# First weights split by VectorE, gate loads moved in the queue, last tile stored in two parts

**Profiler page.** One profiled execution on the slowest core, in us unless ns is written; L12 is line 12 of the kernel. 1 busy time (PEld: TensorE's weight loads), 2 busy tenths in 40 slices (PEclk: granted clock), 3 DMA queues, 4 the chain that ended last, 5 costly groups with the idle time before them and its releaser, 6 DMA issues.

```text
span 2182.7 us, 34606 instructions
## 1 busy us (share of the span) xinstructions
PE 2157.2 (99%) x9504; PEld 1784.5 (82%) x9504; DVE 1493.0 (68%) x2622; ACT 1532.0 (70%) x2622; POOL 1394.3 (64%) x2055
## 2 busy tenths in 40 slices
PE   6999999999999999999999999999999999999998
PEld 5888888888888888888888888888888888888887
DVE  6666666666766666666676666666667666666666
ACT  6777677677777767766776776777677677777765
POOL 8766666666866666666686666666666666666662
PEclk9999999999999999999999999999999999999999
DMA  4111111111211111111121111111112111111110
GB/s 151 52 57 50 50 57 51 50 53 55 71 51 58 50 50 56 52 50 51 57 71 52 58 51 50 53 55 50 50 58 70 52 57 51 50 52 57 50 50 27
DMA packets 44171, 122.22 MB, mean 56 GB/s; under 512 B 4928, under 2 KB 4944, under 8 KB 44128
## 3 DMA queue, kind: packets, MB, share of 16 engines
q1 hardware_dynamic: 44064, 121.65, 18.3%
q0 software_dynamic: 64, 0.07, 0.1%
HBM read 117.51 MB, written 4.19 MB: 56 GB/s over the span
## 4 chain that ended last, share of the span: by engine, by line
PE 98%; DMA 0%; POOL 0%; ACT 0%; DVE 0%; issue 0%; SPq 0%; DVEq 0%; ACTq 0%
PE chain_ps L255 12%; PE down_ps L255 12%; PE chain_ps L257 12%; PE chain_ps L256 12%; PE down_ps L257 12%; PE down_ps L256 12%; PE p_ps L255 6%; PE p_ps L257 6%; PE p_ps L256 6%; PE p_up_ps L255 3%; PE p_up_ps L257 3%; PE p_up_ps L256 3%; DMA w_raw<-w 0%; POOL w_lo L183 0%; POOL w_raw L168 0%
## 5 line engine op out<-in xcount | busy, mean ns | idle before, releaser
L183 POOL TENSOR_TENSOR w_lo<-w_raw,w_hi 128x384 fp32r<-128x384 f32 x864 | 854.6, 1018 | 733.0 <-ACT w_hi L342 733.0
L168 POOL TENSOR_TENSOR w_raw<-w_raw 128x128 f32<-128x128 f32 x1152 | 509.6, 465 | 29.0 <-DMA w_raw<-w 6.4
L255 PE MATMUL chain_ps<-x_hi,w_hi 128*128 128x512 f32 x1152 | 449.1, 390 | 19.4 <-POOL w_lo L183 18.2
L342 ACT CAST w_hi<-w_raw 128x768 fp32r<-128x768 f32 x576 | 388.5, 675 | 86.9 <-PE down_ps L257 80.1
L255 PE MATMUL down_ps<-h_hi,w_hi 128*128 128x512 f32 x1152 | 448.3, 389 | 0.5 <-DVE h_lo L459 0.5
L256 PE MATMUL chain_ps<-x_lo,w_hi 128*128 128x512 f32 x1152 | 448.4, 389 | 0.0
L257 PE MATMUL chain_ps<-x_hi,w_lo 128*128 128x512 f32 x1152 | 448.4, 389 | 0.0
L257 PE MATMUL down_ps<-h_hi,w_lo 128*128 128x512 f32 x1152 | 448.1, 389 | 0.0
L256 PE MATMUL down_ps<-h_lo,w_hi 128*128 128x512 f32 x1152 | 448.1, 389 | 0.0
L363 ACT CAST h_hi<-p_up_ps 128x512 fp32r<-128x512 f32 x288 | 169.0, 587 | 307.0 <-DVE p_up_ps L451 307.0
L474 DVE TENSOR_TENSOR gate<-tap_p,p_up_ps 128x512 f32<-128x512 f32 x288 | 198.0, 687 | 248.6 <-PE p_up_ps L257 248.6
(11 more groups left out here) (46 smaller groups left out, 2852.6 us busy)
## 6 DMA issues: line engine op xcount, KB each, us to landing
w_raw<-w SPq DMA_DIRECT2D x288, 384.0 KB, 3.0
outT<-acc SPq DMA_DIRECT2D x8, 512.0 KB, 4.1
acc<-xT SPq DMA_DIRECT2D x6, 512.0 KB, 9.3
acc<-xT SPq DMA_DIRECT2D x4, 256.0 KB, 6.3
probs_sb<-probs POOLq DMA_DIRECT2D x1, 64.0 KB, 5.1
shared_sb<-shared_gate POOLq DMA_DIRECT2D x1, 8.0 KB, 6.3
```

The source lines that it names most:

```text
L168: nc.gpsimd.tensor_tensor(raw[:, cols(dst, dst)], raw[:, cols(a, a)], raw[:, cols(b, b)], op).then_inc(w_sums, 1)
L183: ins = nc.gpsimd.tensor_tensor(w_lo[:, s, c], w_raw[:, s, c], w_hi[:, s, c].bitcast(F32), ALU.subtract)
L255: nc.tensor.matmul(bank, w_hi[:, s, c], hi, start=start, stop=False, **on)
L342: nc.scalar.copy(w_hi[:, s, c], w_raw[:, s, c]).then_inc(w_hi_done, 1)
```

**Old kernel.**

| what | before |
|---|---|
| median of three runs | 2184.85 us |
| the profiled execution, and its span | 2184.52 us, 2182.7 us |
| busy: TensorE, ScalarE, VectorE, GpSimd | 2157.2, 1532.0, 1493.0, 1394.3 us |
| TensorE's longest wait | 18.2 us, for w_lo by GpSimd, at the start |
| TensorE's next three waits | 0.8, 0.5 and 0.4 us |
| one matmul of 128x512, in the first unit and later | 0.63 us, 0.39 us |
| an x difference: by VectorE while GpSimd idles, by GpSimd | 0.69 us, 1.30 us |
| the last two stores | issued from 2178.37 us on |

**Computes.**

```python
h = x                                     # (16, 256, 256) float32
g = jnp.einsum('bsd,edf->ebsf', h, Wg)    # 8 experts, f = 1024
u = jnp.einsum('bsd,edf->ebsf', h, Wu)
expert_outs = jnp.einsum('ebsf,efd->ebsd', silu(g) * u, Wd)
expert_output = jnp.einsum('be,ebsd->bsd', probs, expert_outs)
shared = jnp.einsum('bsf,fd->bsd', silu(h @ Sg) * (h @ Su), Sd)
out = x + (1 - sg) * expert_output + sg * shared      # sg: one gate of each batch row
```

**Modification.** VectorE, in place of GpSimd, makes the sums and the low parts of the first chunk's weights, in three pieces with a semaphore count each, and the first unit's products wait for their piece. The first chunk's weights come by two transfers. The four first x differences are written to the PSUM banks of the down sums, and x_sum is no longer used for them. The two gate loads are issued by SyncE behind the second weights, and the coefficients are made in the first unit, ahead of h1. For the last unit VectorE makes h0 ahead of the low part of h1. The last tile's addition and its store are in two halves, and the other tile is stored first.

```diff
+            def store_last(g):
+                sp.wait_ge(added[1], g + 1)
+                sp.dma_start(out[2 * g + 1], acc[:, 2 * g + 1]).then_inc(stored, 16)
+                sp.wait_ge(c0_added, 1)
+                sp.dma_start(out[2 * g, :, 0, :], acc[:, 2 * g, 0, :]).then_inc(stored, 16)
+                sp.wait_ge(added[0], g + 1)
+                sp.dma_start(out[2 * g, :, 1, :], acc[:, 2 * g, 1, :]).then_inc(stored, 16)
+
             def load_x(t, c):
                 sp.dma_start(acc[:, t, c, :], xT[t, :, c, :]).then_inc(x_loaded[t][c], 16)
 
+            blocks = A22 * P + P
             load_x(0, 0)
-            load_weights(0, 0)
+            sp.dma_start(w_raw[:, 0, 0:blocks], w[0, 0, :, 0:blocks]).then_inc(w_loaded[0], 16)
             load_x(1, 0)
             load_x(0, 1)
             load_x(1, 1)
-            for k in range(1, SLOTS):
+            sp.dma_start(w_raw[:, 0, blocks : RAW_FORMS * P], w[0, 0, :, blocks:]).then_inc(w0_rest_loaded, 16)
+            load_weights(0, 1)
+            sp.dma_start(shared_sb[:], shared_gate.partition_broadcast(P)).then_inc(shared_loaded, 16)
+            sp.dma_start(probs_sb[:], probs.partition_broadcast(P)).then_inc(probs_loaded, 16)
+            for k in range(2, SLOTS):
                 load_weights(0, k)
             for t in range(2, TILES):
                 sp.dma_start(acc[:, t], xT[t]).then_inc(pair_loaded[t // 2 - 1], 16)
             for g in range(GROUPS):
                 for k in range(SLOTS if g == 0 else 0, CHUNKS):
-                    sp.wait_ge(w_lo_done, g * PER + k - SLOTS + 1)
+                    if g == 0 and k == SLOTS:
+                        sp.wait_ge(w0_lo_done, 3)
+                    else:
+                        sp.wait_ge(w_lo_done, g * PER + k - SLOTS)
                     load_weights(0, k)
                 if g > 0:
                     store(g - 1)
                 with sp.Fori(1, EXPERTS) as e:
                     for k in range(CHUNKS):
-                        sp.wait_ge(w_lo_done, g * PER + e * CHUNKS + k - SLOTS + 1)
+                        sp.wait_ge(w_lo_done, g * PER + e * CHUNKS + k - SLOTS)
                         sp.dma_start(
                             w_raw[:, k % SLOTS, 0 : RAW_FORMS * P],
                             w[bass.ds(e, 1), k, :, :].rearrange("a p c -> (a p) c"),
                         ).then_inc(w_loaded[k % SLOTS], 16)
-            store(GROUPS - 1)
-            sp.wait_ge(stored, 16 * TILES)
+            store_last(GROUPS - 1)
+            sp.wait_ge(stored, 16 * (TILES + 1))
...
-                pool.wait_ge(w_sums, 4 * n + 1)
+                pool.wait_ge(w_sums, 4 * n - 3)
                 step(S2, S1, A11, ALU.subtract)
-                pool.wait_ge(w_sums, 4 * n + 3)
+                pool.wait_ge(w_sums, 4 * n - 1)
                 step(S4, A12, S2, ALU.subtract)
...
             def weight_lo(n, s):
-                pool.wait_ge(w_hi_done, 2 * (n + 1))
+                pool.wait_ge(w_hi_done, 2 * n)
...
-            pool.dma_start(probs_sb[:], probs.partition_broadcast(P)).then_inc(gates_loaded, 16)
-            pool.dma_start(shared_sb[:], shared_gate.partition_broadcast(P)).then_inc(gates_loaded, 16)
-            w_arrived(0, 1)
-            weight_sums(0, 0)
...
-                    weight_lo(n, k % SLOTS)
+                    if not isinstance(n, int) or n > 0:
+                        weight_lo(n, k % SLOTS)
...
+            def first_w(part):
+                pe.wait_ge(w0_lo_done, part + 1)
...
+                    if each and c == 0:
+                        last.then_inc(down_done[0], 1)
...
+                if opening:
+                    first_w(0)
+                else:
+                    pe.wait_ge(w_lo_done, n)
                 after(pe, h_lo_done[0], n - 1)
                 product(chain, s, A11, *x_of(g, B11, first), start=True, stop=True).then_inc(p1_done, 1)
                 after(pe, gate1_done, n)
+                if opening:
+                    first_w(1)
                 product(p53_ps[:], s, S1, *x_of(g, T1, first), start=True, stop=True).then_inc(p5_done, 1)
                 if not isinstance(n, int) or n > 1:
...
+                if opening:
+                    first_w(2)
...
-                    full = x_sum[:, src]
+                    full = x_sum[:, src] if g > 0 else down_ps[:, src // 2, src % 2, :]
...
+            def first_w_hi(first, last):
+                c = slice(first * P, (last + 1) * P)
+                nc.scalar.copy(w_hi[:, 0, c], w_raw[:, 0, c]).then_inc(w0_hi_done, 1)
+
             x_form_hi(0, B11)
-            weight_hi(0, 0, 0)
-            weight_hi(0, 0, 1)
-            for form in range(1, X_FORMS):
+            act.wait_ge(w_loaded[0], 16)
+            first_w_hi(A11, A12)
+            act.wait_ge(w0_sums, 4)
+            first_w_hi(S1, S4)
+            for form in (T1, B21, T2):
+                x_form_hi(0, form)
+            act.wait_ge(w0_rest_loaded, 16)
+            first_w_hi(S3, D1)
+            for form in (B22, T3, T4):
                 x_form_hi(0, form)
...
+                if isinstance(n, int) and n == 0:
+                    coefficients()
...
-                dve.wait_ge(gates_loaded, 32)
+                dve.wait_ge(shared_loaded, 16)
                 nc.vector.tensor_scalar(routed_part[:], shared_sb[:], -1.0, 1.0, ALU.mult, ALU.add).then_inc(coef_steps, 1)
                 nc.vector.tensor_copy(coef[:, ROUTED * BATCH :], shared_sb[:]).then_inc(coef_steps, 1)
-                dve.wait_ge(coef_steps, 2)
-                for e in range(ROUTED):
-                    nc.vector.tensor_tensor(coef[:, e * BATCH : (e + 1) * BATCH], probs_sb[:, :, e], routed_part[:], ALU.mult).then_inc(coef_steps, 1)
-                dve.wait_ge(coef_steps, 2 + ROUTED)
-
-            def first_x():
+                dve.wait_ge(probs_loaded, 16)
+                dve.wait_ge(coef_steps, 1)
+                nc.vector.tensor_tensor(
+                    coef[:, 0 : ROUTED * BATCH].rearrange("p (e b) -> p e b", b=BATCH),
+                    probs_sb[:].rearrange("p b e -> p e b"),
+                    routed_part[:].unsqueeze(1).to_broadcast([P, ROUTED, BATCH]),
+                    ALU.mult,
+                ).then_inc(coef_steps, 1)
+                dve.wait_ge(coef_steps, 3)
+
+            def first_forms():
 
                 x = [[acc[:, t, c, :] for t in range(2)] for c in range(DC)]
-
-                def lo(form, full):
+                sums = [down_ps[:, i // 2, i % 2, :] for i in range(4)]
+                full = {B11: x[0][0], T1: sums[0], B21: x[1][0], T2: sums[1], B22: x[1][1], T3: sums[2], T4: sums[3]}
+
+                def x_lo_of(form):
                     dve.wait_ge(x_hi_done, form + 1)
                     nc.vector.tensor_tensor(
-                        x_lo[:, 0, form], full, x_hi[:, 0, form].bitcast(F32), ALU.subtract
+                        x_lo[:, 0, form], full[form], x_hi[:, 0, form].bitcast(F32), ALU.subtract
                     ).then_inc(x_lo_done, 1)
 
+                def w_lo_of(first, last, parts):
+                    c = slice(first * P, (last + 1) * P)
+                    dve.wait_ge(w0_hi_done, parts)
+                    nc.vector.tensor_tensor(
+                        w_lo[:, 0, c], w_raw[:, 0, c], w_hi[:, 0, c].bitcast(F32), ALU.subtract
+                    ).then_inc(w0_lo_done, 1)
+
+                def w_sum(dst, a, b, op):
+                    d, a, b = (w_raw[:, 0, f * P : (f + 1) * P] for f in (dst, a, b))
+                    nc.vector.tensor_tensor(d, a, b, op).then_inc(w0_sums, 1)
+
+                def x_sum_of(i, a, b):
+                    nc.vector.tensor_tensor(sums[i], a, b, ALU.subtract).then_inc(x_sums, 1)
+
+                x_lo_of(B11)
+                dve.wait_ge(w_loaded[0], 16)
+                w_sum(S1, A21, A22, ALU.add)
+                w_sum(S3, A11, A21, ALU.subtract)
+                dve.wait_ge(w0_sums, 1)
+                w_sum(S2, S1, A11, ALU.subtract)
+                w_lo_of(A11, A12, 1)
+                dve.wait_ge(w0_sums, 3)
+                w_sum(S4, A12, S2, ALU.subtract)
                 dve.wait_ge(x_loaded[0][0], 16)
                 dve.wait_ge(x_loaded[1][0], 16)
-                nc.vector.tensor_tensor(x_sum[:, 0], x[0][1], x[0][0], ALU.subtract).then_inc(x_sums, 1)
-                lo(B11, x[0][0])
-                dve.wait_ge(x_loaded[0][1], 16)
+                x_sum_of(0, x[0][1], x[0][0])
+                w_lo_of(S1, S4, 2)
+                x_lo_of(T1)
                 dve.wait_ge(x_loaded[1][1], 16)
                 dve.wait_ge(x_sums, 1)
-                nc.vector.tensor_tensor(x_sum[:, 1], x[1][1], x_sum[:, 0], ALU.subtract).then_inc(x_sums, 1)
-                lo(T1, x_sum[:, 0])
-                nc.vector.tensor_tensor(x_sum[:, 2], x[1][1], x[0][1], ALU.subtract).then_inc(x_sums, 1)
-                lo(B21, x[1][0])
+                x_sum_of(1, x[1][1], sums[0])
+                x_lo_of(B21)
+                dve.wait_ge(x_loaded[0][1], 16)
```

(46 more changed lines are left out.)

**Forecast.** The prediction took the tensor engine, busy for 99% of the span, to bound the kernel, with gains only where it waits. Head 4 us plus tail 1.6 us made 5.6 us: 2179.2 us, range 2177.0 to 2181.4.

**Outcome.** About level: a run takes 0.29% less time than it did.

The changed kernel took 2178.86 us (median, 2177.75 to 2179.22) against 2185.01 us for the kernel before in the same runs (2184.13 to 2186.0): ratio 0.9971, 95% interval 0.9963 to 0.998. The profiled execution has a span of 2176.5 us, where it was 2182.7 us.

The account below looks back on a forecast made before the run.

Parts of the forecast that it names:

- 4 us to the head: Kernel start: the second chunk starts 5 us earlier, less about 1 us given back by cold matmuls.
- 1.6 us: Kernel end: bytes moved sooner, VectorE's other order and stores under way some 1.5 us sooner together save 1.6 us.
- slow matmuls taking about 1 us back: Head: cold matmuls, 0.63 against 0.39 us, fall partly behind the pause before the second chunk, costing about 1 us.
- GpSimd 0.7 us later (21.16 instead of 20.5 us): Head: after an x difference (1.30 us) and the second low part (2.96 us), GpSimd is ready near 20.5 us.
- the second chunk wait for GpSimd's second low part: Head: the second chunk follows GpSimd's second low part, ready near 20.5 us, and starts 5 us earlier.
- the second unit's start as what the head must move: Head: from the second chunk's first product, 25.67 us before, matmuls run almost without a gap, so that start must move.
- the gate loads' effect: Head transfers: with the gate loads behind them, the second weights land near 8.5 us instead of 10.7.
- the likely case: Whole kernel: 5.6 us saved, 2179.2 us; chance of being faster 0.79.
- The case in which the forecast would end slower: Head: gate packets hold third weights and second tiles beyond 22 us, GpSimd's low part after 27: 2185.4 us; slower 0.02.
- VectorE's operations: Head: nine remaining large operations on the first chunk, 0.69 us alone, up to 1.49 beside GpSimd, end near 16 us.
- the order at the end: Kernel end: VectorE's other order gives 0.25 us of the 1.6 us tail gain.

Follow-up runs that it names:

- the further edits: Changed kernel with ScalarE's first taps before its second high parts: 2178.23 us; plus gate loads behind second tile pair: 2177.91; those loads with early coefficients, without the tap edit: 2177.82.

**Why the time fell by 6 us, and where the forecast had it otherwise.**

**The main cause.** The time fell by 6.15 us (2185.01 to 2178.86), 4.61 us of it at the head and 1.58 us at the end by the two traces. The larger part comes from VectorE making the sums and low parts of the first chunk's weights, from the moment that their first piece lands. GpSimd had made the sums early too, at 4.62 us, but reached the low parts only behind the second chunk's sums, at 13.92 us. So TensorE's first product starts at 5.77 us instead of 18.22, and its third, the first behind the long pause, at 13.80 instead of 20.95. With the gate loads put back at the front and the rest of the change in place, the head still ends 3.55 us sooner than in the kernel before. With the gate loads moved and nothing else changed, it ends 0.91 us sooner, and the median is 2.1 us lower (2183.3 us against 2185.38).

The head's end is read at one mark: the seventh product of the second unit (the one that waits for ScalarE's third copy of that unit's sums), behind which TensorE never stops again before the end. In all eleven traces it starts 4.90 or 4.91 us behind h1 of the first unit on VectorE (h1 is silu times up times coefficient of the second tile). Between them stand h1, its high part on ScalarE, its low part on VectorE, h0, two high parts on ScalarE and the third copy. h1 moved from 25.00 to 20.39 us, which is the whole 4.61 us. In the changed kernel a second chain, through GpSimd's second low part, ends at the same place within about 0.05 us: ScalarE's high part of h0 starts at 23.44 us, 0.04 us behind the end of VectorE's h0 and 0.53 us behind the start of the copy that the other chain leads to, where two copies in a row start 0.48 us apart. The profile's own chain of what ended last goes that second way.

**Where 7.15 us became 4.61.** The third product came 7.15 us sooner. From it to the sum ahead of h1 the changed kernel needs 4.60 us (13.80 to 18.40) instead of 3.17 (20.95 to 24.12), 1.43 us back: behind the pause it takes 3.15 us from the first matmul to the eighth, most of them 0.43 us apart, where the same matmuls before took 1.82 us, most of them 0.23 us apart, 1.33 of the 1.43 us. From that sum's start to h1 it needs 1.99 us instead of 0.88, 1.11 us back: the coefficients now stand between them. 7.15 - 1.43 - 1.11 = 4.61. The forecast has no term for the coefficients.

**Right: the size and place of the gain.** The forecast of 2179.2 us gave 4 us to the head and 1.6 us to the end; measured are 4.61 and 1.58. It also had slow matmuls taking about 1 us back; they took 1.43. That the head's sum came out near is in part luck: VectorE was ready 2.3 us sooner than forecast, GpSimd 0.7 us later (21.16 instead of 20.5 us), the slow matmuls cost more, and the coefficients, 1.11 us, were not counted.

**Incomplete: what bounds the head.** The forecast made the second chunk wait for GpSimd's second low part and took the second unit's start as what the head must move. GpSimd did hold that start for 1.1 us, at 21.21 us. But with the gate loads put behind the second pair of tiles, GpSimd was ready 2.9 us sooner, the second unit started at 20.35 us, and the kernel took 2178.97 us, as much as before that edit: the time came back as two waits for ScalarE's copies inside the unit (0.42 and 0.53 us). In two more executions with the changed kernel's head, those with the end or only its order put back, the second unit did not wait for GpSimd at all (20.51 and 20.71 us), and the seventh product came later, at 25.86 and 26.06 us. The step that the forecast missed is the chain behind h1. Moving the coefficients away from h1 as well brought 2177.82 us. The estimate came out near because both chains end close together.

**Wrong: the gate loads' effect.** The forecast had the second weights at 8.5 us and no later harm in the likely case. They landed at 9.2 us, and the stretch of low rate, down to 53 GB/s, moved to 7.7 to 9.9 us, where it delays the third weights and the second pair of tiles, for which GpSimd waited 1.72 us. It cost nothing that shows, since the chain behind h1 ended as late: with the loads behind that pair the kernel took 2178.97 us. The case in which the forecast would end slower, GpSimd's second low part after 27 us, did not come: it ended at 21.16 us. The same small packets at the front of the changed kernel put the seventh product 1.06 us later, and the median 1.5 us higher (2180.38 us). The shared gates are 64 bytes for each partition (16 numbers). The Trainium skill, "DMA: Bandwidth & Descriptors", Specifications, asks for at least 512 B in a transfer for line rate; the trace agrees in kind, with 53 to 147 GB/s in the trough against 304 to 352 just ahead of it and about 400 behind it, though it does not divide the cost between the gates and the 512-byte rows of the probabilities.

**Wrong: VectorE's operations.** The forecast let its large operations end near 16 us, at up to 1.49 us each beside GpSimd. They ended at 13.73 us, though there were twelve of them behind 6.0 us (four differences, six low parts of x, two of weights) and not the nine that it counted. With the x differences in PSUM, VectorE's low part of a difference took 0.69 us beside GpSimd's sums; with the differences in SBUF it took 0.94 us, the four sums 3.48 instead of 2.70 us, and the kernel 2179.62 us. The Trainium skill, "GPSIMD Engine Reference", Specifications, says that GpSimd shares its SBUF interfaces with VectorE, with contention where VectorE's instruction has two SBUF inputs; these two pairs of durations agree. Of the 0.76 us of that run the trace shows 0.55 us in h1, which is within what the head of equal code varies by.

**Wrong: the order at the end.** The forecast gave it 0.25 us. Started first, h0 makes TensorE begin the down product of the first-stored tile 0.37 us later, and the three additions then run back to back behind it. With the old order and everything else changed, the last addition ended 6.45 us behind the last chain product instead of 6.53, and the kernel took 2178.66 us. The end's 1.58 us are the split addition (0.46 us) and the stores that start ahead of it (1.1 us); with the whole end as it was, the kernel took 2180.29 us and its end 11.39 us instead of 9.76.

**Open.** How the head's gain divides between the weights on VectorE, the single coefficient operation and the PSUM differences was measured only for the last, 0.55 us of the head by the trace, and that is not clear of the noise. How much of it is the gate loads' lies between 0.9 us by the traces and 2.1 us by the medians. Whether the chain behind h1 or GpSimd's would be later in most executions of the changed kernel is not known from the few that were traced. The gains of the further edits, 0.6 to 1.0 us, lie within the intervals of their ratios.

**What to carry to other kernels.**

Find the mark behind which the bound engine never stops again, and the event whose distance to it is the same in several traces; a wait just ahead of it, even one of 1.1 us on the critical engine, may be hiding another that ends as late, and then removing it gains nothing. At a kernel's start, give the first data's preparation to whichever engine idles, keep small broadcast loads away from what a chain waits for, and look at what the engines' program order puts ahead of the first use. At its end, issue each store as soon as its piece is done: the gain is in the bytes that are under way before the last addition ends.

**What the runs showed of the hardware that was not expected.**

The point at which the matmuls became fast moved between kernels that are equal up to there. After TensorE's pause the third product's matmuls start 0.43 us apart in all of them, which is 512 columns at the 1.2 GHz level (512 / 0.43 us), and later ones 0.23 us apart, near the 2.4 GHz level (512 / 0.23 us is 2.2 GHz). From the third product's start the slow ones lasted 3.15 us in the changed kernel, 4.0 us with only the order at the end undone, and 4.9 us with the end as it was, three kernels with the same code in the head; from the third product to h1 they took 6.59, 7.05 and 7.41 us. The granted clock is printed as 1.00 throughout (here the changed kernel's windows: length, TensorE's busy time and matmuls, granted clock, DMA share, GB/s), so it does not tell the two levels apart here; the distance of the starts does.

```profile
11.00:14.00 3.00, 0.20 (x1) 1.00 1.01 409
14.00:17.00 3.00, 3.00 (x8) 1.00 1.04 426
17.00:20.00 3.00, 2.21 (x9) 1.00 1.00 399
```

That this stretch moves by up to 0.8 us with the same code is also why single traces of these variants cannot be compared by their spans, but only by distances between marks.
